# Second attention and feed-forward: loop over tiles with stages in turn, or one sequence of 128 units

**Profiler page.** One profiled execution on the slowest core, in us unless ns is written; L12 is line 12 of the kernel. 1 busy time (PEld: TensorE's weight loads), 2 busy tenths in 40 slices (PEclk: granted clock), 3 DMA queues, 4 the chain that ended last, 5 costly groups with the idle time before them and its releaser, 6 DMA issues. The chain is left out here.

```text
span 2394.0 us, 32445 instructions
## 1 busy us (share of the span) xinstructions
PE 2021.7 (84%) x8828; PEld 1125.7 (47%) x8829; DVE 1281.1 (54%) x3964; ACT 775.8 (32%) x1386; POOL 364.9 (15%) x342
## 2 busy tenths in 40 slices
PE   6775799999999999957008999999599999999997
PEld 3452434444444444426004555555345645564555
DVE  3322465564655646546655666666444455455544
ACT  2210155444554444522002333333222322332232
POOL 1023000000000000323372000000211321232130
PEclk8766899999999999975559999999799999999999
DMA  5534323232231322226220111111201001100110
GB/s 184 192 126 162 109 84 122 64 108 87 90 123 58 111 84 75 74 75 227 86 101 31 44 44 44 44 44 44 96 1 40 26 18 35 39 22 18 39 35 9
DMA packets 113469, 180.25 MB, mean 75 GB/s; under 512 B 22505, under 2 KB 71631, under 8 KB 112248
## 3 DMA queue, kind: packets, MB, share of 16 engines
q1 hardware_dynamic: 94456, 129.12, 16.7%
q0 software_dynamic: 14720, 46.06, 6.0%
q10 hardware_dynamic: 4224, 4.19, 0.6%
HBM read 108.08 MB, written 70.80 MB: 75 GB/s over the span
## 5 line engine op out<-in xcount | busy, mean ns | idle before, releaser
L991 DVE TENSOR_REDUCE nm<-MX 128x2 f32<-128x1024 f32 x256 | 312.8, 1222 | 279.2 <-PE MX L873 278.2
L789 ACT ACTIVATE PT<-EX 128x512 f32<-128x512 f32 x512 | 277.7, 597 | 98.2 <-PE EX L861 96.0
L1596 PE MATMUL gp<-gate,xT 128*128 x568 | 259.2, 600 | 0.6 <-ACT xT L1546 0.6
L1639 DVE SCALAR_TENSOR_TENSOR z<-z,nrm,dz (+1 forms) x511 | 111.9, 219 | 84.0 <-DVE nrm L1638 83.6
L1596 PEld LDWEIGHTS gp<-gate,xT 128*128 128x128 f32 x568 | 104.0, 193 | 104.9 <-issue 104.9
L2065 DVE TENSOR_TENSOR pm<-PS,wd 128x1024 f32<-128x1024 f32 (+3 forms) x128 | 104.6, 824 | 87.7 <-PE PS L1920 87.7
L1793 POOL DMA_INDIRECT gt<-scratch_ys,slot x64 | 65.0, 1015 | 518.7 <-POOLq L91 427.8
L886 PE MATMUL AV<-PT,V 128*32 128x512 f32 x1024 | 140.5, 622 | 0.6 <-ACT OT L824 0.6
L861 PE MATMUL EX<-Qs,Ks 50*128 50x512 f32 x512 | 131.4, 510 | 9.1 <-ACT PT L789 4.6
L1604 PE MATMUL yp<-lin,hidT 128*128 x568 | 134.5, 380 | 0.8 <-ACT hidT L1563 0.8
L861 PEld LDWEIGHTS EX<-Qs,Ks 50*128 50x128 f32 x512 | 48.9, 188 | 183.0 <-issue 89.7
(11 more groups left out here) (351 smaller groups left out, 3325.7 us busy)
## 6 DMA issues: line engine op xcount, KB each, us to landing
W<-in_W POOLq DMA_DIRECT2D x16, 1024.0 KB, 8.0
scratch_parts<-parts SPq DMA_DIRECT2D x32, 512.0 KB, 3.9
Qs<-scratch_parts SPq DMA_DIRECT2D x192, 64.0 KB, 2.2
Ks<-scratch_parts SPq DMA_DIRECT2D x192, 64.0 KB, 2.2
scratch_xs<-zeros SPq DMA_DIRECT2D x8, 1152.0 KB, 7.5
xt<-scratch_xs SPq DMA_DIRECT2D x71, 128.0 KB, 2.0
scratch_ys<-ysb SPq DMA_DIRECT2D x71, 128.0 KB, 1.7
gate<-in_gate SPq DMA_DIRECT2D x16, 512.0 KB, 12.4
```

Source lines behind the costliest of these rows:

```text
L789: A(PT[:, t % 2, 2 * p + e, :], EX[:, (4 * t + 2 * p + e) % 3, :], ACT.Exp).then_inc(e_done, 1)
L991: v.tensor_reduce(nm[:, g % 2, :, s], MX[:, :, :], AX.X, ALU.max, negate=True).then_inc(max_taken, 1)
L1596: mm = M(gp[:, g, :], xT[:, c, :], gate[:, c, ds(e, 1), g * HID:(g + 1) * HID].squeeze(1), start=(c == 0), stop=(c == C - 1))
L1639: link(V.scalar_tensor_tensor(out=z[:, :, ds(t, 1)].squeeze(2), in0=last, scalar=nrm[:, 1:2], in1=dz[:, :, ds(t, 1)].squeeze(2), op0=ALU.m ...
```

**Old kernel.**

| | before |
|---|---|
| time, median of 3 runs | 2397.89 us (2397.88 to 2403.92) |
| the profiled execution | 2395.89 us, its span 2394.0 us |
| TensorE busy in the span | 2021.7 us (84%) |
| VectorE busy | 1281.1 us (54%) |
| ScalarE busy | 775.8 us (32%) |
| GpSimd busy | 364.9 us (15%) |
| 1950 to 2100 us: TensorE, VectorE, ScalarE busy | 141.8, 72.2, 45.3 us of 150, granted clock 1.00 |
| 2250 to 2394 us: the same | 124.7, 69.1, 36.7 us of 144, granted clock 0.96 |

**Reference program.**

```python
def hebbian_scan(q, k, v, gamma):
    # W_t = exp(-gamma_t*dt) * W_{t-1} + eta * (k_t outer v_t); out_t = q_t @ W_t
    ...
x = x + bk_features @ w_bk + b_bk
xn2 = layernorm(x, ln2_g, ln2_b)
qkv = (xn2 @ w_qkv + b_qkv).reshape(b, n, 3, H, HD)
q, k, v = (qkv[:, :, 0], qkv[:, :, 1], qkv[:, :, 2])
heb = hebbian_scan(q, k, v, gamma)
x = x + heb @ w_out + b_out
xn3 = layernorm(x, ln3_g, ln3_b)
x = x + jax.nn.gelu(xn3 @ w_ff1 + b_ff1) @ w_ff2 + b_ff2
...
# and, outside: x + attention(xn) + experts(xn)
```

**Patch.** The work between two tiles is cut into shares of one PSUM bank (`t2`, `t3` transposes, `qk`, `v` projections, `wo` output products, `h`, `y` the two feed-forward products), and `shares(b, u)` says which of them go beside unit u of tile b: those of tile b+1's projections and of tile b-1's output products and feed-forward. All four streams are written out, without loops, in the order of the 128 units. The scores have three PSUM banks with a semaphore step for each, the values one, the second feed-forward product two, in which it adds up over the eight parts of the hidden layer, and all other shares take turns in two banks (`WB`). The hidden layer is kept two parts deep, the values of odd tiles get a place of their own, and the decays two. The result of tile b-2 is added and sent at unit 0 of tile b. Cut to its core (the old code is above):

```diff
+def shares(b, u):
+    if b < 0:
+        return (("t2", 0), ("t2", 1)) + tuple(("qk", k * HP + m) for m in range(HP) for k in range(2)) + tuple(("v", j) for j in range(J))
+    if b == B:
+        return (("wo", 0), ("wo", 1), ("t3", 0), ("t3", 1), ("h", 0)) + tuple(
+            s for f in range(1, FT) for s in (("h", f), ("y", f - 1))) + (("y", FT - 1),)
+    full = {0: (("t2", 0), ("wo", 0)), 1: (("t2", 1), ("wo", 1)), 2: (("v", 0), ("qk", 0)), 3: (("v", 1), ("qk", 4)), 4: (("v", 2),),
+            5: (("v", 3), ("t3", 0), ("t3", 1)), 6: (("qk", 1),), 7: (("h", 0), ("qk", 5)), 8: (("y", 0), ("h", 1)),
+            9: (("y", 1), ("h", 2)), 10: (("y", 2), ("h", 3)), 11: (("y", 3), ("h", 4), ("qk", 2)), 12: (("y", 4), ("h", 5), ("qk", 6)),
+            13: (("y", 5), ("h", 6)), 14: (("y", 6), ("h", 7), ("qk", 3)), 15: (("y", 7), ("qk", 7))}[u]
+    return tuple(s for s in full if (b + 1 < B if s[0] in ("t2", "qk", "v") else b > 0))
...
+place = {}
+for b in range(-1, B + 1):
+    for u in range(NU if 0 <= b < B else 1):
+        for kind, n in shares(b, u):
+            if kind != "y":
+                place[kind, b, n] = len(place)
...
+    v_odd = sb("v_odd", [P, J, HW])
+    vt = (area[:, 2 * HP * N:3 * HP * N].rearrange("p (j n) -> p j n", n=HW), v_odd[:, :, :])
...
-    hTh, hTl = sb("hTh", [P, FT, N], F32R), sb("hTl", [P, FT, N], F32R)
+    hTh, hTl = sb("hTh", [P, 2, N], F32R), sb("hTl", [P, 2, N], F32R)
...
-    PA = ctx.enter_context(nc.psum_tensor("PA5", [P, 2, 512], F32))
-    PS = ctx.enter_context(nc.psum_tensor("PS5", [P, 4, 512], F32))
-    PO = ctx.enter_context(nc.psum_tensor("PO5", [P, 2, 512], F32))
+    S = ctx.enter_context(nc.psum_tensor("S5", [P, 3, 512], F32))
+    PO = ctx.enter_context(nc.psum_tensor("PO5", [P, 512], F32))
+    Y = ctx.enter_context(nc.psum_tensor("Y5", [P, 2, 512], F32))
+    WB = ctx.enter_context(nc.psum_tensor("WB5", [P, 2, 512], F32))
...
+    def wait_filled(eng, w):
+        eng.wait_ge(filled, w + 1)
+    def wait_freed(eng, w):
+        eng.wait_ge(freed[w % 2], w // 2 + 1)
...
+                elif kind == "h":
+                    k = (b - 1) * FT + n
+                    wait_filled(act, w)
+                    if k >= 2:
+                        act.wait_ge(h_ready, k - 1)
+                        act.wait_ge(y_done, k - 1)
+                    A(hid[:, n % 2, :], bank(w), ACT.Gelu_apprx_tanh, bias=bf1[:, n:n + 1]).then_inc(freed[w % 2], 1)
+                    wait_freed(act, w)
+                    A(hTh[:, n % 2, :], hid[:, n % 2, :], ACT.Copy).then_inc(high_ready, 1)
...
+            def copy_values(g):
+                b, hp = divmod(g, HP)
+                act.wait_ge(av_done, (g + 1) * J)
+                if b:
+                    wait_filled(act, place["wo", b, 1])
+                A(hebT[:, hp, :], PO[:, :], ACT.Copy).then_inc(heb_ready, 1)
...
+            for t in range(LAST + 1):
+                b, u = divmod(t, NU)
+                if t == 0:
+                    act.wait_ge(w_low, 1)
+                elif t % J == 0:
+                    copy_values(t // J - 1)
+                for kind, n in shares(b, u):
+                    share(kind, b, n)
+                if u == 3 and b + 1 < B:
...
+            def scores(t):
+                g, c = divmod(t, J)
+                b, hp = divmod(g, HP)
+                if c == 0:
+                    wait_freed(pe, place["qk", b - 1, hp])
+                    wait_freed(pe, place["qk", b - 1, HP + hp])
+                if t:
+                    pe.wait_ge(p_ready, 2 * t - 1)
                 for e in range(2):
                     half = slice(e * DH, (e + 1) * DH)
+                    M(S[:, (2 * t + e) % 3, 0:N - c * P], qkT[half, HP + hp, c * P:(c + 1) * P], qkT[half, hp, c * P:N],
+                      start=True, stop=True).then_inc(s_done, 1)
+            def values(t):
+                g, c = divmod(t, J)
+                b, hp = divmod(g, HP)
+                if c == 0 and g:
+                    pe.wait_ge(heb_ready, g)
+                if c == 0 and hp == 0:
+                    wait_freed(pe, place["v", b - 1, J - 2])
+                    wait_freed(pe, place["v", b - 1, J - 1])
+                pe.wait_ge(p_ready, 2 * t + 2)
                 for e in range(2):
-                    mm = M(PO[e * DH:(e + 1) * DH, hp % 2, c * P:N], vt[:, c, (2 * hp + e) * DH:(2 * hp + e + 1) * DH], pm[:, u % 2, e, 0:N - c * P],
+                    mm = M(PO[e * DH:(e + 1) * DH, c * P:N], vt[b % 2][:, c, (2 * hp + e) * DH:(2 * hp + e + 1) * DH], pm[:, t % 2, e, 0:N - c * P],
                            start=(c == 0), stop=(c == J - 1))
                 mm.then_inc(av_done, 1)
...
+            def share(kind, b, n):
+                if kind == "y":
+                    k = (b - 1) * FT + n
+                    pe.wait_ge(h_ready, k + 1)
+                    if n == 0 and b > 1:
+                        pe.wait_ge(moved, 2 * (b - 1))
+                    for j in range(J):
+                        for i, (h, w2) in enumerate(((hTh, Wf2h), (hTl, Wf2h), (hTh, Wf2l))):
+                            mm = M(Y[:, j // 2, j % 2 * D:(j % 2 + 1) * D], h[:, n % 2, j * P:(j + 1) * P], w2[:, n, :],
+                                   start=(n + i + j % 2 == 0), stop=(n + i + j % 2 == FT + 2))
+                    mm.then_inc(y_done, 1)
+                    return
+                w = place[kind, b, n]
+                o = bank(w)
+                if w >= 2:
+                    wait_freed(pe, w - 2)
...
+            pe.wait_ge(w_low, 2)
+            scores(0)
+            for t in range(LAST + 1):
+                b, u = divmod(t, NU)
+                if t < LAST:
+                    scores(t + 1)
+                for kind, n in shares(b, u):
+                    share(kind, b, n)
+                values(t)
+            for kind, n in shares(B, 0):
+                share(kind, B, n)
...
+            def decayed(t):
+                g, c = divmod(t, J)
+                b = g // HP
+                n = N - c * P
+                if g % HP == 0:
+                    ve.wait_ge(wd_ready, b * J + c + 1)
+                if t >= 2:
+                    ve.wait_ge(av_done, t - 1)
+                for e in range(2):
+                    ve.wait_ge(s_done, 2 * t + e + 1)
+                    V.tensor_tensor(pm[:, t % 2, e, 0:n], S[:, (2 * t + e) % 3, 0:n], weights(b, c), ALU.mult).then_inc(p_ready, 1)
...
+            def finish(b):
+                ve.wait_ge(y_done, (b + 1) * FT)
+                for i in range(2):
+                    V.tensor_tensor(ost[:, 2 * i:2 * i + 2, :], Y[:, i, :].rearrange("p (j d) -> p j d", j=2),
+                                    y_all[:, b * J + 2 * i:b * J + 2 * i + 2, :], ALU.add).then_inc(moved, 1)
+            def beside(b, u):
+                if u == 0:
+                    if b >= 2:
+                        finish(b - 2)
+                    if b + 1 < B:
+                        differences(b + 1)
+                elif u == 2 and b >= 1:
+                    variance()
+                elif u == 3 and b >= 1:
+                    normed("xh3", b - 1)
+                elif u in (7, 8) and b >= 1:
+                    add_experts(b - 1, u - 7)
+                elif u in (9, 10) and b + 2 < B:
+                    add_green(b + 2, u - 9)
+                elif u == 11 and b + 2 < B:
+                    moments(b + 2, range(J))
+                    variance()
+                elif u == 12 and b + 2 < B:
+                    normed("xh2", b + 2)
...
+            for t in range(LAST + 1):
+                b, u = divmod(t, NU)
+                if t < LAST:
+                    decayed(t + 1)
+                beside(b, u)
+                for kind, n in shares(b, u):
+                    share(kind, b, n)
+            finish(B - 2)
+            for kind, n in shares(B, 0):
+                if kind == "t3" and n == 0:
+                    variance()
+                    normed("xh3", B - 1)
+                share(kind, B, n)
+                if kind == "t3" and n == C - 1:
+                    add_experts(B - 1, 0)
+                    add_experts(B - 1, 1)
+            finish(B - 1)
```

More of the change, by code:

```diff
@@ L1687, in phase_attention1 @@
     NU = HP * J
+    LAST = B * NU - 1
     x_all, y_all, ident, anti = G["x_all"], G["y_all"], G["ident"], G["anti"]
@@ L1690, in phase_attention1 @@
     mhalf, dcol, ccol, slot1, weight1, decay_mask = (G[n] for n in ("mhalf", "dcol", "ccol", "slot1", "weight1", "decay_mask"))
+    def shares(b, u):
[15 more added lines that the diff above has]
+                    place[kind, b, n] = len(place)
+    norm_no = {key: i for i, key in enumerate([("xh2", 0), ("xh2", 1)] + [
+        key for b in range(B + 1) for key in (("xh3", b - 1), ("xh2", b + 2)) if 0 <= key[1] < B])}
     with ExitStack() as ctx:
@@ L1702, in phase_attention1, with weights @@
         Wf2h, Wf2l = sb("Wf2h", [P, FT, D], F32R), sb("Wf2l", [P, FT, D], F32R)
-        place = x_all[:, :, :].rearrange("p t d -> p (t d)")
```

(220 more changed lines are left out.)

171 lines of the change are left out of this document (33 added, 138 removed).

**Forecast.** TensorE, with gaps, was taken to bound the kernel where the change acts. Of its waits 36 us were to be won, less 6 us of costs (4 and 2): 30 us off 2398, so 2368 us, between 2354 and 2388 us.

**Outcome.** The edit cost 1.1% of the run time.

| | before | after |
|---|---|---|
| time, median | 2398.18 us | 2426.74 us |
| ratio, 95% interval | | 1.0108 (1.0092 to 1.0125) |
| span of the profiled execution | 2394.0 us | 2425.4 us |
| TensorE busy in the span | 2021.7 us | 2048.4 us |
| from the first scores to the end | 644.9 us | 675.1 us |

The account below looks back on a forecast made before the run.

Parts of the forecast that it names:

- TensorE bounds the stage and 36 us of its waits can be filled: Behind 1770 us TensorE idles 45 us in five long kinds of wait; other tiles' work fills all but 9, winning 36.
- No product is added, so TensorE's own work stays: The change takes no product away and adds none, so TensorE's own work was to stay the same.
- Coupling of the units costs 0.5 us per tile, 4 us in all: VectorE's chunks in one unit now and then hold TensorE, and first-tile units lack products beside attention: 0.5 us per tile, 4 us.
- The last tile keeps its waits and the late store costs 2 us: Last tile: waits of 5.1 us for rows and 4.2 us stay; result added after eight partial products, then stored, 2 us.
- The other side: banks and strict order hold TensorE in every unit, 2422 us: Tight coupling holds TensorE 0.45 us in each of 128 units, adding 58 us: 2422 us; chance of slower by over 0.3%: 0.08.
- VectorE's extra 2 to 3 us per tile are off the path: Splitting the product of scores and decay adds VectorE two or three microseconds per tile, off the path, as it is five to six tenths busy.

**Why the prediction was wrong.**

The prediction was 2368 us and 30 us faster; measured were 2426.74 us, 28.6 us slower (ratio 1.0108, 1.0092 to 1.0125).

**The main cause.** In seven units of a tile in the new sequence TensorE does part n-1 of the second feed-forward product and then part n of the first. Part n of the second, in the next unit, needs ScalarE's gelu and copy and VectorE's subtraction, 2.2 us. Where no projection of the next tile stands between, it has only 1.3 to 1.7 us of attention products before it, and waits. Those waits are 26.6 us, 34 of up to 1.6 us. With the two shares swapped in seven units and nothing else, they are 0.9 us and the kernel takes 2397.86 us (ratio to the kernel before 0.9993, 0.9978 to 1.0008). The second cause is the start. Tile 1's normalised rows are asked for in the first unit but made behind the first decayed scores, one wait of 7.7 us, and with it the granted clock fell to 0.83 and 0.66 of full speed in two stretches of 10 us. With these rows made earlier and nothing else, the kernel takes 2412.68 us; from the first scores to the end that is 10.2 us less than the changed kernel, and the other 4 us lie ahead of the stage and are not put down to the edit. Both edits together give 2388.49 us, a ratio of 0.9954 (0.9937 to 0.9970).

The sum, from the first scores to the end (644.9 us before, 675.1 us after), goes by kinds of TensorE's time. The idle kinds that the change was made for (normalised and transposed rows, decayed scores, copied values and the low half not ready) fell from 45.9 to 9.8 us, 36.1 us won. The two new waits, for the hidden layer and at the start, are 34.3 us. Waits for a PSUM bank to come free grew from 6.1 to 13.9 us, 7.8 us lost, and idle time that the list of waits does not name grew by 0.6 us. TensorE's busy time rose by 23.4 us. 17 us of it stay with both edits (606.4 against 589.4 us; 0.8 of these lie behind the last output products, where the granted clock was 0.85 and 0.89); the other 6.4 us were nearly all a lower granted clock, 2.7 us in tile 0 and 3.3 us in the last attention tile. -36.1 + 34.3 + 7.8 + 0.6 + 23.4 = 30.0 us.

Point by point:

- *TensorE bounds the stage and 36 us of its waits can be filled.* Right: 36.1 us of these waits went. What stayed are the last tile's 4.9 us for the normalised rows, its 4.1 us for the low half, and 0.8 us once for the copied values. The gain was there, and other terms ate it.
- *No product is added, so TensorE's own work stays.* The instructions stayed (8828), their time did not: a steady tile has 78.36 us of busy time for 76.07 us. Most of the rise is in the projections, 23.1 us in a tile for 21.0. A projection share of 512 columns takes 1.75 us in an unbroken row of eight (14.00 us) and 1.81 to 1.92 us from start to start between attention products, a part of the first feed-forward product 1.47 us for 1.38. Grouping the shares, four stretches fewer, took 0.35 us off a tile. The step that took busy time from the instruction count was wrong by 17 us.
- *Coupling of the units costs 0.5 us per tile, 4 us in all.* This is the step that turned the sign: it cost 42 us (26.6 us for the hidden layer, 7.7 us at the start and 7.8 us more for banks). The estimate came from how full VectorE is, not from any chain. The trace of the kernel before had the three links, in one tile:

```profile
L1870 ACT ACTIVATE hid<-PS,bf 128x512 f32<-128x512 f32 x8 | 5.4, 673 | 0.0
L1872 ACT ACTIVATE hTh<-hid 128x512 fp32r<-128x512 f32 x8 | 5.1, 632 | 0.3
...
L2096 DVE TENSOR_TENSOR hTl<-hid,hTh 128x512 fp32r<-128x512 f32 x8 | 5.5, 692 | 6.5 <-ACT hTh L1872 6.5
```

That is 673, 632 and 692 ns for gelu, copy and subtraction, and the diff had the order of the shares: 2.0 us and the gaps between them (2.2 us in the changed kernel's trace) against 1.3 to 1.7 us of products. It came to 0.8 us on average in four units of each steady tile and in eight of the last attention tile.
- *The last tile keeps its waits and the late store costs 2 us.* Right, near enough: from the last output products to the end it is 48.3 us, against 45.6 us before (2348.37 to 2394.0), 2.7 us more. 1.5 us of that lie behind TensorE's last product (4.0 us to the end of the span for 2.5), as forecast for the late store; the rest goes with two waits for the hidden layer, 1.5 us, which the prediction did not have here.
- *The other side: banks and strict order hold TensorE in every unit, 2422 us.* The time came within 5 us of that, but for the most part not by this way. 58 us of such waits were meant; waits for a PSUM bank are 13.9 us in all, 7.0 us for the three of the scores, 4.9 us for the one of the values and 2.0 us for the two shared ones. And a wait that was taken away did not come back as another, as tight coupling would have it: alone the two edits took 10.2 and 29.5 us off the time from the first scores to the end, together 39.7 us, the sum.
- *VectorE's extra 2 to 3 us per tile are off the path.* Right about the path, and VectorE was busy only 0.8 us more in a tile (42.4 for 41.6).

The 3.3 us of the last attention tile (57.42 us busy in the changed kernel, 54.08 with both edits) are not put down to the edits, for the reason given in the last section.

**What to carry to other kernels.**

When stages are woven into one sequence, check each value that crosses from one unit to the next by its own chain: its producers' durations, taken from the profile, against the products that lie between in program order, and not against the length of a unit. Put the producer first among a unit's shares and the consumer last. Fill the start of the pipeline too: what the first unit wants must be made while the bounding engine is still busy with the prologue.

Count also what weaving costs the bounding engine itself. Here, with both edits made, TensorE was 17 us busier for the same products, against 27 us of idle time that weaving took away.

**What the runs showed of the hardware.**

**Breaking up rows of equal products.** TensorE's busy time for the same instructions rose by 3% (76.07 to 78.36 us) when runs of one kind were broken up, at a granted clock of 1.00. The records point to where it is paid: the first product of `Y` takes 0.39 us behind the attention's half-width products and 0.28 us behind a part of the first feed-forward product, which has weights of 128 x 128 as it has itself.

In the slow case the load of its weights is on record from the same time as the product (both 1848.76 us in the changed kernel), in the quick case 0.24 us ahead of it (2013.22 and 2013.46 us with both edits). The kernel before has a 0.39 us record too, once in a tile and in the middle of a row of the same products, behind a wait of 0.1 us, and there too the load starts with the product (both 2067.13 us). So neither the change of kind nor that of shape need be the cause in itself; it may be any place where the weights are not loaded ahead. No run separates these.

**The clock.** In the last attention tile VectorE is late once by 2.3 us in all five kernels that have the sequence, behind the same products. With both edits, and with the swapped shares alone, the clock stayed at full speed (1.00 over that tile); in the changed kernel and in the one with tile 1's rows made early it fell (0.95). In the kernel that has both edits and, besides, the shares of two units done together four times in a tile, it fell for a shorter time (0.97). Here are the scores behind that wait, first with both edits, then with the rows early alone:

```profile
2300.37 1.13 PE L1951 MATMUL S<-x_all 64*128 64x512 f32 x4 [2.32 <-DVE pm L2084]
```

```profile
2314.02 2.08 PE L1951 MATMUL S<-x_all 64*128 64x512 f32 x4 [2.32 <-DVE pm L2084]
```

The same four records take 1.13 and 2.08 us, close to the ratio of the two clock levels, 2.4 and 1.2 GHz, and the stage loses 3.3 us. The Trainium skill, in TensorE: Matmul & The Clock Gate, Part 1, says that the gate has just these two levels and follows how busy TensorE has been, on a period that runs freely and is not reset by the kernel. The trace agrees with the levels, and with the second in so far as the same wait drew the lower level in some kernels and not in others. The order of the shares alone does not decide it, as the third kernel in which it fell has the swapped order. What does was not isolated, so a few microseconds of such a difference should not be put down to an edit.
